# Sixteen-bit halves in an eight-core transformer, GRU, pooling and oscillator kernel

## The chip, the cores and the metric

One Trainium2 chip; the program runs on all 8 of its cores, each with 8 of the 64 batch rows and all of the weights. Nothing is exchanged between cores. The time is that of the slowest core, in device microseconds.

## The reference

Four blocks follow one another, each added to its input (`x` is 64 x 32 x 256, `cond` 64 x 256):

```python
# 1 transformer block, conditioned by cond (16 heads of 128, T = 32)
ada = cond @ ada_w + ada_b                  # shift1, scale1, gate1, shift2, scale2, gate2
x1 = ln(x) * (1 + scale1) + shift1
q, k, v = heads(x1 @ qkv_w + qkv_b)
a = softmax(q k^T / sqrt(128)) v
x_ = x + gate1 * (a @ out_w + out_b)
x2 = ln(x_) * (1 + scale2) + shift2
L0 = x_ + gate2 * (gelu(x2 @ ffn_w1 + ffn_b1) @ ffn_w2 + ffn_b2)
# 2 GRU over the 32 steps, state starts at cond
# 3 eight blocks of 4 steps: blk = sum of rows; keys = rms(blk @ Wk) * w; s = keys . q
#   att = softmax(s) blk;  L2 = layernorm(x + att @ Wo) * gamma + beta
# 4 32 RK4 steps of a coupled oscillator, driven by x:  dq = q - q^3/3 - p + drive + tanh(q) @ J + b
x = x + L0(x); x = x + L1(x); x = x + L2(x); x = x + L3(x)
```

## The kernel before

Features lie on the 128 partitions (two chunks, `KC = 2`), the core's 256 tokens (`TOK`) on the free axis. A product that must keep fp32 accuracy is made of three matmuls: each operand is split into a high part and a rest, and `three` (L410) sums high x high, low x high and high x low in PSUM. In attention and FFN the parts are fp32r (four bytes); in the GRU and the oscillator they are fp16.

Five engines run programs written out by hand and meet at semaphores. The order within an engine is the order of its program, so one wait holds up all that stands behind it.

- **Start.** SyncE's queue loads `x_all`, `cond`, `small`, then the first two of six ada groups (`ADA_FIRST`, 512 KB), then weights. Layer norm 1 is one mean product, `center`, squares, one variance product, `Ln` and `Exp`, over all 256 tokens at a time; chunk 0 of the modulation is VectorE's, chunk 1 GpSimd's (L1556 to L1560).
- **Attention** is four units of four heads (`NU`, `HU`). A unit has two weight slots (`u % 2`); SyncE reloads a slot once its split is through (`load_unit`). ScalarE makes `W_hi` of the next unit, VectorE the rest of chunk 0, GpSimd the rest of chunk 1 (L1573), then GpSimd splits `out_w` (`wosp`), the FFN weights (`fsp`) and `w_ih` (`ihsp`). TensorE runs `project_qk`, `scores`, `project_v` of unit u among `attend` and `head_sum` of unit u - 1. In units 1, 2 and 3 `ada_tiles` (L425) makes one further ada group between the first two projections: GATE1, SCALE2, SHIFT2. Unit 1 waits there for `ld_ada2`, one load of 1 MB for all four remaining groups, which stands in SyncE's queue behind `load_wo(1)`.
- **Idle products** (`keep_busy`, L523) are matmuls on a zero tile, `IDLE[i]` of them at seven places.
- **Layer norm 2 and the FFN** are as norm 1, then eight steps `up`, `down` with ScalarE's Gelu made twice and VectorE's rest `g_lo`.
- **GRU** (L746): 32 steps in which TensorE, ScalarE and VectorE take turns; GpSimd adds the state to the rows and sums the blocks (`blk`).
- **Tail of block 3** (L778 to L803, L1006 to L1023, L1352 to L1405): VectorE closes the last block sum, TensorE makes the last keys, the mean square, scores and the last projections in fp32, one after the other; then pooling, the mean and variance of the rows, and ScalarE's table for the tanh of block 4.
- **Block 4** (L806): 32 steps of four stages, TensorE, VectorE and ScalarE in turns.

Of the kernel before, what the change touches and what calls it, by code (L numbers as in the profile page):

```python
# [14 lines left out]
P = 128  # L15
# [68 lines left out]
IDLE = (25, 14, 16, 24, 18, 48, 16)  # L84
# [16 lines left out]
FILL = 9  # L101

# [34 lines left out]
LAST_STATE = gru_at(T - 1, "h1")  # L137


def build(nc, xT, small, cond, ada_w, qkv_w, out_w, ffn_w1, ffn_w2, w_ih, w_hh, wk, wo, coup, out):  # L140
# [16 lines left out]
    with ctx:  # L157
# [10 lines left out]
        raw, raw_wo, W_hi, W_lo, wo_hi, wo_lo, a_w = row(  # L168
            perm, ("raw", [P, 2, KC, 3, HU * DH], F32), ("raw_wo", [P, 2, HU, D], F32),
            ("W_hi", [P, 2, KC, 3, HU * DH], F32R), ("W_lo", [P, 2, KC, 3, HU * DH], F32R),  # L170
            ("wo_hi", [P, 2, HU, D], F32R), ("wo_lo", [P, 2, HU, D], F32R))
        (ada_sb, xc, sq, rs, x_hi, x_lo, qk, V, Pr, BD, o_hi, o_lo, mx, sm, a_end) = row(
            a_w, ("ada_sb", [P, KC, 6 * D], F32), ("xc", [P, KC, TOK], F32), ("sq", [P, KC, TOK], F32), ("rs", [P, TOK], F32),
            ("x_hi", [P, KC, TOK], F32R), ("x_lo", [P, KC, TOK], F32R), ("qk", [P, HU, 2, TOK], F32),
            ("V", [P, 2, NT, HU * DH], F32), ("Pr", [P, NT * HU, T], F32), ("BD", [P, 2, NT * HU, P], F32),
            ("o_hi", [P, 2, TOK], F32R), ("o_lo", [P, 2, TOK], F32R), ("mx", [P, NT * HU], F32), ("sm", [P, NT * HU], F32))
        f1_hi, f1_lo, f2_hi, f_top = row(
            a_end, ("f1_hi", [P, KC, MLP], F32R), ("f1_lo", [P, KC, MLP], F32R), ("f2_hi", [P, MC, D], F32R))

# [12 lines left out]
        assert r_end <= perm + 2 * slot + HU * D * 4  # L192

# [5 lines left out]
            l_at, ("g_hi", [P, MC, TOK], F32R), ("g_lo", [P, MC, TOK], F32R), ("gel", [P, 2, TOK], F32),  # L199
# [6 lines left out]
        (hp, gi_b, l_end) = row(  # L206
            l_end, ("hp", [P, 2, CB, 3], F16), ("gi_b", [P, 2, T, 2, CB], F16))
# [18 lines left out]
        VB, STAT, IDLE_BANK = (QB[0], KB[0]), SB, KB[1]  # L226
        UP = (0, 1, 2)
        ADA_BANK = {SCALE1: OB[1], SHIFT1: OB[0], GATE1: SB, SCALE2: SB, SHIFT2: SB, GATE2: OB[0]}
        ADA_UNIT = {1: GATE1, 2: SCALE2, 3: SHIFT2}
# [4 lines left out]
        LAST_KEY_BANK, SCORE_BANK, RMS_BANK, MEAN_BANK, VAR_BANK = 5, 6, 0, 1, (3, 2)  # L234
# [22 lines left out]
        gru_pe, gru_act, gru_dve, gru_out, gru_set, blk_s, blk_p, split_s, id_s, gi_dn, gi_hi, gi_part, hh_dn, jsp, eye_s, bhn_s, wom_s, pp0, rk_set, idle_s, first_q, first_k, hh_hi, first_hi, first_v, mod_pool, gi_late, brz_s = (sem(n) for n in (  # L257
            "gru_pe", "gru_act", "gru_dve", "gru_out", "gru_set", "blk_s", "blk_p", "split_s", "id_s", "gi_dn", "gi_hi", "gi_part", "hh_dn", "jsp", "eye_s",
# [95 lines left out]
        def _(sp):  # L354
# [21 lines left out]
            sp.dma_start(ada_sb[:, :, 0:first], ada_w[:, :, 0:first]).then_inc(ld_ada, 16)  # L376
# [32 lines left out]
        def _(pe):  # L409
# [38 lines left out]
            def project_first():  # L448

                hs_ = slice(0, DH)  # L450
                pe.wait_ge(xhi, KC)
                halves = ((QB, 1, first_q), (KB, 2, first_k))
                for t, (banks, kc0, kc1) in enumerate(halves):
# [5 lines left out]
                    for c in range(KC):  # L459
                        pe.wait_ge(xlo, c + 1)  # L460
                        pe.matmul(to, W_hi[:, 0, c, t, hs_], x_lo[:, c, :], start=False, stop=False)
# [19 lines left out]
            def scores(u, h):  # L481
# [3 lines left out]
                if h == 0 and u:  # L485
                    pe.wait_ge(ada_dn, u + 2)
# [46 lines left out]
            stat([x_all[:, c, :] for c in range(KC)], ps[:, STAT, 0:TOK]).then_inc(ln_pe, 1)  # L533
            keep_busy(IDLE[1])
            pe.wait_ge(sqd, KC)
            stat([sq[:, c, :] for c in range(KC)], ps[:, STAT, TOK:2 * TOK]).then_inc(ln_pe, 1)
# [205 lines left out]
            pe.wait_ge(gated, 6)  # L742
# [1005 lines left out]
```

## Time and profile before

| | |
|---|---|
| median of 3 runs (lowest, highest) | 310.26 us (309.45, 311.25) |
| the profiled execution | 309.13 us |
| its spans, core by core | 305.7 to 307.4 us; the page is of core 1, 307.4 us |
| attention with both norms, FFN | 0 to 110 us |
| GRU | 112 to 168 us |
| tail of block 3 | 168 to 181 us |
| block 4 | 181 to 307 us |

The stages are read from the lines of the instructions. A stage's cost is read along the chain of work that ended last; busy shares say little here, as block 4 (41% of the span) is a chain of short instructions whatever the engines' shares are.

### The profile page before, as it was taken

To read this page: it belongs to the slowest core of one execution; us is meant where nothing else is said; L and a number is where in the kernel's file an instruction comes from. 1 tells how busy PE (TensorE), PEld (TensorE's weight loads), DVE (VectorE), ACT (ScalarE), POOL (GpSimd) and SP (SyncE) were. 2 spreads that over 40 slices of the span, in tenths; PEclk is the share of its full clock that TensorE was granted. 3 is DMA by queue.
4 is the path that set the end of the run, shared out by engine and by line. 5 is a ranking of instruction groups with operands and counts; after the bars stand their busy time and mean duration, and the time that the engine had idled before them with its cause. 6 is when DMAs were issued, how large, how long until landed. Compare 5 with 4: busy or idle time off the path is not lost.

```text
span 307.4 us, 11362 instructions; the slowest of 8 cores (305.7 to 307.4 us)
## 1 busy us (share of the span) xinstructions
PE 240.3 (78%) x4357; PEld 215.1 (70%) x4357; DVE 224.2 (73%) x1328; ACT 117.5 (38%) x540; POOL 133.6 (43%) x338
## 2 busy tenths in 40 slices
PE   7893999999999989988998866566666666666664
PEld 6983889898889978878987755455555555555553
DVE  3744367756655566655555469999999999999997
ACT  2662254434216545433335154432333333333331
POOL 3669479959502313232223016533333333333331
PEclk9798599999999995555555555555555555555555
DMA  6999982400000000000000000000000000000000
GB/s 133 305 310 308 337 293 84 158 3 2 0 2 0 2 3 3 2 4 3 2 4 4 0 0 3 3 3 11 3 3 3 11 3 3 3 11 3 3 3 11
DMA packets 5158, 15.72 MB, mean 51 GB/s; under 512 B 1008, under 2 KB 1392, under 8 KB 4976
## 3 DMA queue, kind: packets, MB, share of 16 engines
q1 hardware_dynamic: 5104, 15.00, 15.4%
q8 instruction: 34, 0.56, 0.7%
q14 instruction: 20, 0.16, 0.2%
HBM read 14.74 MB, written 0.26 MB: 49 GB/s over the span
## 4 chain that ended last, share of the span: by engine, by line
DVE 45%; PE 38%; DMA 6%; issue 5%; ACT 3%; POOL 1%; SPq 1%; DVEq 0%; ACTq 0%
PE ps L415 13%; PE ps L693 8%; DVE ps L1423 6%; DMA ada_sb<-ada_w 6%; DVE ps L1428 5%; DVE cubed L1437 4%; DVE th_h L1417 4%; DVE cubic L1433 4%; PE ps L703 2%; PE ps L710 2%; PE ps L507 2%; PE ps L661 2%; PE ps L428 2%; DVE s_p L1478 2%; DVE s_p L1466 2%
## 5 line engine op out<-in xcount | busy, mean ns | idle before, releaser
L811 PE MATMUL ps<-th_h,J_h 128*128 128x8 f16 x2048 | 77.7, 170 | 48.1 <-ACT th_h L1045 47.5
L811 PEld LDWEIGHTS ps<-th_h,J_h 128*128 128x128 f16 x2048 | 66.6, 105 | 59.4 <-ACT th_h L1045 58.3
L1045 ACT ACTIVATE th_h<-ps 128x16 f16<-128x16 f32 x127 | 23.4, 184 | 82.4 <-DVE ps L1423 82.3
L1437 DVE TENSOR_TENSOR_SCAN cubed<-cubic 128x64 f32<-128x64 f32 x128 | 36.3, 284 | 0.0
L693 PE MATMUL ps<-hp,hh_b 128*128 128x8 f16 x768 | 32.9, 170 | 1.6 <-DVE hp L1333 1.4
L1655 POOL TENSOR_TENSOR V__146<-Pp,Kt 128x64 f32<-128x64 f32 x32 | 10.2, 318 | 49.6 <-DVE Pp L1492 49.6
L693 PEld LDWEIGHTS ps<-hp,hh_b 128*128 128x128 f16 x768 | 27.7, 104 | 4.9 <-DVE hp L1333 1.8
L1423 DVE SCALAR_TENSOR_TENSOR ps<-ps,cubed 128x16 f32<-128x16 f32 x127 | 23.4, 185 | 1.1
L1625 POOL TENSOR_TENSOR xtb<-xtb,terms__116 128x16 f32<-128x16 f32 x32 | 7.3, 228 | 38.1 <-DVE terms__116 L1336 38.0
L1428 DVE SCALAR_TENSOR_TENSOR ps<-ps,cubed 128x16 f32<-128x16 f32 x127 | 23.5, 185 | 0.1
L1417 DVE TENSOR_TENSOR th_h<-ps,th_h 128x16 f16<-128x16 f32 x127 | 21.9, 172 | 1.0 <-ACT ps L1047 1.0
L1047 ACT ACTIVATE ps<-ps 128x16 f32<-128x16 f32 x127 | 21.4, 168 | 0.1
L1325 DVE TENSOR_TENSOR_SCAN ps<-chain,ps 128x48 f32<-128x48 f32 x32 | 8.4, 262 | 16.3 <-ACT chain L980 15.3
L1433 DVE SCALAR_TENSOR_TENSOR cubic<-ps,cubed 128x48 f32<-128x48 f32 x96 | 20.1, 209 | 0.0
L415 PE MATMUL ps<-x_hi,W_hi 128*128 128x256 f32 x60 | 19.2, 319 | 0.1
L415 PE MATMUL ps<-x_hi,W_lo 128*128 128x256 f32 x60 | 17.8, 297 | 0.0
L415 PE MATMUL ps<-x_lo,W_hi 128*128 128x256 f32 x60 | 17.7, 295 | 0.0
L526 PE MATMUL ps<-idle 128*128 128x128 bf16 x205 | 15.4, 241 | 1.0 <-DVE idle L1057 1.0
L703 PE MATMUL ps<-hp,hh_b 128*128 128x8 f16 (+1 forms) x256 | 15.9, 180 | 0.0
L1101 DVE TENSOR_SCALAR qk<-ps,vec 128x256 f32<-128x256 f32 x16 | 7.7, 483 | 11.0 <-PE ps L415 10.1
L980 ACT ACTIVATE chain<-ps 128x16 f32<-128x16 f32 x32 | 6.2, 193 | 24.9 <-PE ps L693 24.7
L870 ACT ACTIVATE qk<-ps,vec 128x256 f32<-128x256 f32 x16 | 7.6, 474 | 20.7 <-PE ps L415 19.8
(238 smaller groups left out, 686.4 us busy)
## 6 DMA issues: line engine op xcount, KB each, us to landing
raw<-qkv_w SPq DMA_DIRECT2D x6, 768.0 KB, 11.3
raw_wo<-out_w SPq DMA_DIRECT2D x4, 512.0 KB, 10.8
raw<-qkv_w SPq DMA_DIRECT2D x3, 512.0 KB, 8.1
ada_sb<-ada_w SPq DMA_DIRECT2D x1, 1024.0 KB, 13.1
f_raw<-ffn_w SPq DMA_DIRECT2D x2, 512.0 KB, 8.9
f_raw<-ffn_w SPq DMA_DIRECT2D x1, 1024.0 KB, 6.0
hh<-w_hh SPq DMA_DIRECT2D x1, 768.0 KB, 13.7
ih_raw<-w_ih SPq DMA_DIRECT2D x1, 768.0 KB, 4.8
```

The costliest lines, as they stand in the source:

```text
L415: r = pe.matmul(out_, lhsT, rhs, start=first and i == 0, stop=last and i == n - 1, skip_group_check=skip)
L526: pe.matmul(ps[:, IDLE_BANK, 0:P], idle[:, :], idle[:, :], start=True, stop=True)
L693: r = pe.matmul(gate_sum(gate, t)[:, c, :], hh_b[:, w_, k, ms], hp[:, part, k * B:k * B + B, 2], start=False, stop=part == 1 and k == KC - ...
L703: r = pe.matmul(state_sums(t)[:, 0:n, c * B:c * B + B], hh_b[:, w_, k, ms], hp[:, 0:n, k * B:k * B + B, 2], start=False, stop=w_ == 0 and ...
L811: return pe.matmul(to[:, c * B:c * B + B], J_h[:, w_, kk, c * P:c * P + P], th_h[:, k % 2, part, kk * B:kk * B + B], start=first, stop=las ...
L1045: act.activation(th_h[:, k % 2, 0, :], before, ACT.Tanh).then_inc(rk_act, 1)
L1047: act.activation(th_ps, point, ACT.Tanh).then_inc(rk_act, 1)
L1417: inc(TT(th_h[:, k % 2, 1, :], th_ps if t or k > 1 else th[:, :], th_h[:, k % 2, 0, :], Su))
L1423: inc(STT(before, high_part, scale, wz, M, Ad))
L1428: inc(STT(point, couplings(k), scale, wz, M, Ad))
L1433: inc(STT(places(k + 1), couplings(k).unsqueeze(2).to_broadcast(shape), scale, wz.unsqueeze(2).to_broadcast(shape), M, Ad))
L1437: inc(dve.tensor_tensor_scan(flat(cubed[:, :, :]), factors(k), addends(k), 0.0, M, Ad))
```

## The change

- Attention and FFN operands are fp16 pairs in place of fp32r pairs (`W_hi`, `W_lo`, `x_hi`, `x_lo`, `wo_*`, `o_*`, `f1_*`, `f2_*`, `g_*`): the same number of matmuls, splits and copies, each with a two-byte output.
- Both norms work in halves of 128 tokens: twice as many instructions of half the length, and the second half of an engine's step beside the next engine's first.
- The first ada load is issued from ScalarE's queue. The second is cut: GATE1 (256 KB) stays behind `load_wo(1)`, the other three groups (768 KB) come after `load_unit(3)`, which itself moves ahead of `load_wo(2)`, `hh`, `wk`, `wo`, `cp`. GATE1 is made in unit 2, SCALE2 in unit 3, SHIFT2 after the last head; unit 1 makes none.
- GpSimd splits `J`, `f1` after unit 3's weights and `f2` after the last `out_w`. It gets fp16 pairs of `wk` and the centred `wo` to make during the FFN, and of three block sums in the GRU.
- Idle products: 14 to 2, 24 to 6, 18 to 2, 48 to 22.
- The last keys and projections: what is known ahead of the last state is added up in PSUM beforehand, in fp16; the last state goes in as `hp` pairs, which the GRU's last step now makes. VectorE's last block sum is gone. The means come ahead of the pooling. The squares of the late rows are cut between ScalarE and VectorE and summed, so that one fp32 variance product of 192 columns replaces two. The late root goes behind the table load, and the drive of rows 1 to 7 into the first oscillator step.

```diff
-IDLE = (25, 14, 16, 24, 18, 48, 16)
+IDLE = (25, 2, 16, 6, 2, 22, 16)
-            ("W_hi", [P, 2, KC, 3, HU * DH], F32R), ("W_lo", [P, 2, KC, 3, HU * DH], F32R),
+        W_hi, _ = row(hi_at, ("W_hi", [P, 2, KC, 3, HU * DH], F16))
+        W_lo, _ = row(hi_at + 2 * slot, ("W_lo", [P, 2, KC, 3, HU * DH], F16))
...
-        ADA_UNIT = {1: GATE1, 2: SCALE2, 3: SHIFT2}
+        ADA_UNIT = {2: GATE1, 3: SCALE2}
...                                          # SyncE
-            sp.dma_start(ada_sb[:, :, 0:first], ada_w[:, :, 0:first]).then_inc(ld_ada, 16)
...
             load_wo(1)
-            sp.dma_start(ada_sb[:, :, first:], ada_w[:, :, first:]).then_inc(ld_ada2, 16)
+            for own in (slice(2 * P * GATE1, 2 * P * GATE1 + 2 * P), slice(2 * P * SHIFT2, 12 * P)):
+                sp.dma_start(ada_sb[:, :, own], ada_w[:, :, own]).then_inc(ld_ada2 if own.start == 2 * P * GATE1 else ld_ada3, 16)
+                if own.start == 2 * P * GATE1:
+                    load_unit(3)
+            load_wo(2)
             for dst, src in ((hh, w_hh), (wk_sb, wk), (wo_sb, wo), (cp, coup)):
                 sp.dma_start(dst[:, :, :], src).then_inc(ld_late, 16)
-            load_wo(2)
-            load_unit(3)
             load_wo(3)
...                                          # TensorE
-                if u:
+                if u in ADA_UNIT:
                     pe.wait_ge(soft, at(u - 1, SOFT, "sub"))
-                    if u == 1:
-                        pe.wait_ge(ld_ada2, 16)
+                    pe.wait_ge(ld_ada2 if u == 2 else ld_ada3, 16)
                     ada_tiles(ADA_UNIT[u])
...
+            ada_tiles(SHIFT2)
             keep_busy(IDLE[3])
-            pe.wait_ge(gated, 4)
-            stat([x_all[:, c, :] for c in range(KC)], ps[:, STAT, 0:TOK]).then_inc(ln_pe, 1)
+            for i in range(2):
+                pe.wait_ge(gated, KC + KC * (i + 1))
+                stat([x_all[:, c, half(i)] for c in range(KC)], mean(i)).then_inc(ln_pe, 1)
...
-            pe.wait_ge(blk_s, 1)
-            for i in range(KC * KC):
-                r = block_product(last_key_ps, wk_sb, i, KEY_BLOCKS, NBLK)
-            r.then_inc(l_pe, 1)
+            pe.wait_ge(bh_s, 6)
+            pe.wait_ge(wp_s, 4)
+            known_part(*last_blocks[0])
+            pe.wait_ge(keys_act, 2)
+            known_part(*last_blocks[1])
+            pe.wait_ge(gru_dve, gru_at(T - 1, "h1"))
+            last_state(last_key_ps, wk_p, 1, 0)
+            last_state(last_key_ps, wk_p, 0, 0)
+            pe.wait_ge(gru_dve, gru_at(T - 1, "h2"))
+            last_state(last_key_ps, wk_p, 0, 1).then_inc(l_pe, 1)
...
+            pe.wait_ge(l_dve, 17)
+            pe.matmul(variances(1), ones[:, :], yt2[:, PARTS[1], 0, :], start=True, stop=True).then_inc(l_pe, 1)
...                                          # ScalarE
+            act.dma_start(ada_sb[:, :, 0:first], ada_w[:, :, 0:first]).then_inc(ld_ada, 16)
             act.preload_act_table_set(LOG_EXP)
...
+            log(0)
+            root(0)
+            log(1)
             act.preload_act_table_set(EXP_TANH)
...
+                    if (t, k) == (0, 2):
+                        root(1)
...                                          # GpSimd
+            for i, (into, src) in enumerate(((wk_p, wk_sb), (wo_p, wo_c))):
+                if i:
+                    pool.wait_ge(l_prep, 5)
+                TS(into[:, 0, :, :], src[:, :, :], 1.0, None, M).then_inc(wp_s, 1)
+                pool.wait_ge(wp_s, 2 * i + 1)
+                TT(into[:, 1, :, :], src[:, :, :], into[:, 0, :, :], Su).then_inc(wp_s, 1)
```

## Rows read from the trace of the kernel before

**Rows 1.** The page: span, and granted clock in 40 slices (tenths of full speed).

```profile
span 307.4 us, 11362 instructions; the slowest of 8 cores (305.7 to 307.4 us)
...
PEclk9798599999999995555555555555555555555555
```

**Rows 2.** The chain that ended last, in order: start us, us, what.

```profile
18.26 13.06 DMA ada_sb<-ada_w
31.46 1.85 PE ps L428 x8
33.31 2.76 PE ps L415 x12
...
51.67 1.53 PE ps L415 x12
```

**Rows 3.** Waits from 24.3 to 48.1 us: total us, times, longest us.

```profile
PE ps L428 <- DMA ada_sb<-ada_w: 5.3, 1, 5.3
```

**Rows 4.** Stages: PE, PEld, DVE, ACT, POOL busy; clock; DMA share; GB/s.

```profile
28.00:31.00 3.00, 0.00 (x0) 0.00 (x0) 0.00 (x0) 0.00 (x0) 2.92 (x4) 0.50 0.98 332
...
34.00:38.00 4.00, 4.00 (x33) 3.71 (x33) 1.80 (x5) 1.51 (x3) 1.90 (x2) 0.50 0.99 332
```

**Rows 5.** TensorE in order of time: first products of units 1, 2, 3.

```profile
24.23 0.28 PE L415 MATMUL ps<-x_hi,W_hi 128*128 128x256 f32 x1
...
48.22 0.28 PE L415 MATMUL ps<-x_hi,W_hi 128*128 128x256 f32 x1
...
48.70 0.28 PE L415 MATMUL ps<-x_hi,W_lo 128*128 128x256 f32 x1
...
64.67 0.28 PE L415 MATMUL ps<-x_hi,W_hi 128*128 128x256 f32 x1
```

**Rows 6.** TensorE in order of time: runs of two-byte products.

```profile
94.94 2.84 PE L526 MATMUL ps<-idle 128*128 128x128 bf16 x48
...
111.46 0.21 PE L661 MATMUL ps<-y_hi,ih_hi 128*128 128x80 f16 x1 [0.41 <-DVE y_lo L1284]
...
112.30 0.20 PE L661 MATMUL ps<-y_lo,ih_hi 128*128 128x80 f16 x1
```

**Rows 7.** Order of time at the start, ScalarE.

```profile
10.33 0.63 ACT L895 ACTIVATE W_hi<-raw 128x512 fp32r<-128x512 f32 x1 [1.80 <-DMA raw<-qkv_w]
```

**Rows 8.** Order of time, unit 1: SyncE's issue, GpSimd's splits.

```profile
28.77 1.38 SPq L364 DMA_DIRECT2D raw<-qkv_w  x2
...
37.56 4.21 POOL L1573 TENSOR_TENSOR W_lo<-raw,W_hi 128x512 fp32r<-128x512 f32 x3
```

**Rows 9.** Groups to 115 us: count, busy us, mean ns, idle before.

```profile
L1074 DVE TENSOR_TENSOR xc<-xc,ada 128x256 f32<-128x256 f32 x6 | 2.4, 422 | 0.3 <-ACT sq L836 0.3
...
L1279 DVE TENSOR_TENSOR xtb<-ysc,xo 128x80 f32<-128x80 f32 x2 | 0.4, 292 | 0.0
...
L1570 POOL TENSOR_SCALAR J_h<-cp 128x512 f16<-128x512 f32 x1 | 1.5, 1488 | 4.2 <-DMA cp<-coup 4.2
...
L1576 POOL TENSOR_TENSOR J_h<-cp,J_h 128x512 f16<-128x512 f32 x1 | 1.6, 1636 | 0.0
...
L1614 POOL TENSOR_TENSOR xtb<-ysc,xo 128x176 f32<-128x176 f32 x2 | 1.1, 571 | 9.1 <-DVE ysc L1274 9.1
```

**Rows 10.** Order of time: block 3's tail.

```profile
167.17 0.22 POOL L1623 TENSOR_TENSOR blk_part<-blk_part,xtb 128x16 f32<-128x16 f32 x1
...
168.66 1.89 PE L710 MATMUL ps<-blk,wk_sb 128*128 128x16 f32 x8 [1.20 <-DVE blk L1354]
...
174.71 0.29 DVE L1380 TENSOR_TENSOR s_bp<-ps,s_at 128x128 f32<-128x128 f32 x1 [0.47 <-PE ps L710]
...
176.57 2.65 PE L802 MATMUL ps<-yt,ones 128*128 128x64 f32 x8 [0.98 <-ACT yt L1017]
...
179.72 0.36 ACT L1022 ACTIVATE frs<-frs 128x192 f32<-128x192 f32 x1
...
180.10 1.28 ACT L1023 ACT_TABLE_LOAD   x1
```

More of the change, by code:

```diff
@@ L788, in _ @@
             r.then_inc(l_pe, 1)
-            pe.wait_ge(keys_act, 2)
-            for i in range(KC * KC):
-                r = block_product(proj_ps, wo_c, i, PROJ_BLOCKS, NBLK)
-            r.then_inc(l_pe, 1)
             pe.wait_ge(gru_out, T)
@@ L798, in _ @@
             r.then_inc(l_pe, 1)
-            for i, rows in enumerate(PARTS):
-                pe.wait_ge(l_act, 5 + i)
-                for c in range(KC):
-                    r = pe.matmul(variances(i), ones[:, :], yt2[:, rows, c, :], start=c == 0, stop=c == KC - 1)
-                r.then_inc(l_pe, 1)
+            pe.wait_ge(l_act, 5)
+            for c in range(KC):
+                r = pe.matmul(variances(0), ones[:, :], yt2[:, PARTS[0], c, :], start=c == 0, stop=c == KC - 1)
+            r.then_inc(l_pe, 1)
+            pe.wait_ge(l_dve, 17)
+            pe.matmul(variances(1), ones[:, :], yt2[:, PARTS[1], 0, :], start=True, stop=True).then_inc(l_pe, 1)
             pe.wait_ge(jsp, 2)
@@ L937, in _ @@
             norm(2)
-            high(2)
+            for i in range(2):
+                for c in range(KC):
+                    high(c, i, (modn, 10 + 4 * i + 2 + c + 1))
             act.preload_act_table(ACT.Gelu)
@@ L1160, in _ @@
             center(1)
-            dve.wait_ge(rsd, 1)
-            modulate(0, ((None, M),))
+            for i in range(2):
+                dve.wait_ge(rsd, i + 1)
+                modulate(0, i, None, M)
             dve.wait_ge(ld_small, 32)
@@ L1402, in _ @@
-            step(r)
-            dve.wait_ge(l_prep, 9)
-            dve.wait_ge(l_dve, 16)
-            TT(Dr[:, 0:ROWS, :, :], Dr[:, 0:ROWS, :, :], yt2[:, 0:ROWS, :, :], Ad).then_inc(drv, 1)
+            dve.wait_ge(l_dve, 13)
+            early, late = PARTS
+            n_late = late.stop - late.start
+            step(TT(yt[:, early, :, :], yt[:, early, :, :], awo[:, :, :].unsqueeze(1).to_broadcast([P, ROWS, KC, B]), Ad))
+            for c in range(KC):
+                step(TT(yt[:, late, c, :], yt[:, late, c, :], awo[:, c, :].unsqueeze(1).to_broadcast([P, n_late, B]), Ad))
@@ new lines, in _, with drive @@
+            rk_start()
+            dve.wait_ge(l_dve, 16)
+            TT(yt2[:, late, 1, :], yt[:, late, 1, :], yt[:, late, 1, :], M).then_inc(sq_s, 1)
+            dve.wait_ge(l_act, 6)
+            dve.wait_ge(sq_s, 1)
+            step(TT(yt2[:, late, 0, :], yt2[:, late, 0, :], yt2[:, late, 1, :], Ad))
+            def drive(rows, n):
+                for c in range(KC):
+                    r = STT(yt2[:, rows, c, :], yt[:, rows, c, :], gb[:, c:c + 1], frs[:, rows, :], M, M)
+                step(r)
+                dve.wait_ge(l_dve, n)
+                TT(Dr[:, rows, :, :], Dr[:, rows, :, :], yt2[:, rows, :, :], Ad).then_inc(drv, 1)
@@ L1408, in _ @@
+            dve.wait_ge(l_prep, 9)
+            dve.wait_ge(l_act, 8)
+            drive(slice(0, 1), 18)
             for t in range(T):
```

357 lines of the change are left out of this document (204 added, 153 removed).

## The prediction

> **What bounds the kernel now.** I read the page first: 307.4 us of span, and a granted clock of 9 tenths or more from slice 6 to slice 15, with a hole around the fifth slice, then 5 tenths in the GRU and block 4 [rows 1]. The profiled execution took 309.13 us, 1.13 less than the median of the three runs, 310.26. I sum against the profiled one and add 1.1 at the end. Block 4 and the GRU's 32 steps are nearly untouched, so I read the chain of waits up to 112 us and from 168 to 181 us.
>
> The chain shows one thing that is not work: the second ada load, 13.06 us from its issue at 18.26, which ends when TensorE starts the eight ada products of unit 1 at 31.46 [rows 2]. The waits put a price on it, 5.3 us of an idle TensorE [rows 3]. A second price stands behind it: after the idle stretch the granted clock is 0.50, the lower of the two levels, and it stays there through 34 to 38 us, with TensorE fully busy [rows 4]. Twelve projections took 2.76 us there and 1.53 in unit 2 [rows 2]. Where units begin tells the whole loss: unit 1 starts at 24.23, unit 2 at 48.22, unit 3 at 64.67, so unit 1 took 23.99 and unit 2 16.45 [rows 5]. In unit 2 TensorE is what ends the waits.
>
> **The change, part by part.**
>
> *The start: 0 (0.6 gained to 0.8 lost).* The first ada load leaves SyncE's queue ahead of the weights and shares the DMA engines with `x_all` from the beginning. ScalarE issues it ahead of a table load, with nothing queued behind that is due. But the first projection also needs the first weights, for which ScalarE waited 1.80 us until 10.33 [rows 7], and the bytes up to there are the same. Halves add instructions to GpSimd's chunk of the modulation. What is saved and lost is each below a microsecond.
>
> *fp16 for fp32r.* Splits and copies cost the same, since their sources stay fp32. TensorE's products get shorter: an fp32r product of 256 columns follows the one before by 0.120 us (48.22 to 48.70 in four steps) [rows 5]. Two-byte products stand in the trace at 80 columns (0.84 us for 23 steps, 36.5 ns) and 128 (2.84 for 48, 59 ns with the last one's latency, about 56 without) [rows 6]. The line through 36.5 and 56 gives 109 ns at 256; the same per column as at 80 gives 117. I take 110, near the line, since 128 is the nearest row: 10 ns a product (3 to 11), 15 ns for one of 512 columns.
> Unit 0: 48 products and 12 long ones, 0.65; I take 0.5. Unit 2: 72 and 12, 0.9; I take 0.8. Unit 3 and its tail: 102 and 12, 1.2; I take 1.0, as the last heads wait for ScalarE and VectorE in between. FFN: 96, 0.96.
>
> *The ada products of unit 1.* The stall and the clock's hole go together. What is late next in unit 1 I take from unit 2: 16.45, less the head sum that unit 1 does not have (6 x 0.12 = 0.7), less the ada products, which unit 1 no longer makes (1.85 at the lower level [rows 2], about 0.9 at the full one), less 66 x 10 + 12 x 15 ns = 0.84 for fp16: 14.0. The other engines do not get faster, so I add 0.3. 23.99 - 14.3 = 9.7 gained (8.7 to 10.5).
> What hides the rest: GATE1 is a quarter of the load, stands at the same place in the queue and is due only in unit 2, near 39 us. The queue's next issue, `load_unit(3)`, now waits for unit 1's splits (about 25 us, for it stood at 28.77 behind `load_wo(2)` before [rows 8]); `load_wo(2)`, `hh`, `wk`, `wo` and `cp` stand behind that wait, and the first of their users, GpSimd's split of `out_w` 2, waits for a head sum of unit 2 anyway. GpSimd's splits of unit 2 came at 37.56, after a wait of 4.2 us for `cp` and the 1.5 us of `J_h` [rows 8, 9]. Both now stand in unit 3, so they come at about 32 to 36 us, ahead of unit 2's start near 38. If a load is late there, TensorE stands still again; that is a rival below.
>
> *Norm 2 in halves: 0.7 (0 to 1.2).* Six steps hand over to the next engine. A VectorE instruction of 256 columns takes 422 ns, one of 80 takes 292 [rows 9], so one of 128 about 330: each hand-over comes 0.1 us earlier, and the second half runs beside. The idle products are 48 of 56 ns on the path before the FFN's first product [rows 6]; 22 end earlier, and the rests of `x` decide. SHIFT2's products and 6 idle ones stand where 24 idle ones stood, beside VectorE's gate.
>
> *GpSimd's new pairs.* By the rows of `J_h`, 1488 and 1636 ns, the two pairs of `wk` and `wo` take 6.3 us, behind `wo_c`; GpSimd had waited 9.1 us there for the late rows [rows 9]. 2 us of cover are left, so they cost nothing themselves (up to 3 us if VectorE and GpSimd slow one another). I take 0.35 off the FFN's gain for `g_lo` beside them: 0.6 (-2.4 to 1.0).
>
> *The tail: 2.2 (1.2 to 2.8).* The last keys began at 168.66 and took 1.89 us [rows 10]. Now GpSimd's last block pair must be there, two instructions after 167.39 of 0.22 to 0.45 us each [rows 10], about 168.2; then 36 fp16 products at up to 36.5 ns [rows 6], until about 169.4: 1.2 gained. The last projections stood between the scores and `s_bp` at 174.71 and ended its wait; they are now ahead, and ScalarE's Exp comes 0.15 earlier. The variances took 2.65 us in eight records of which the last four are of 192 columns [rows 10]; two of these go and the early ones no longer hold them up, 1.1. The late root, 0.36, goes behind the table load that lasts until 181.38 [rows 10]. Against it stand VectorE's square, sum and early oscillator instructions, 0.6. The GRU's last step gets one scan and one difference, which stand beside the known parts.
>
> Sum: 0.5 + 9.7 + 0.8 + 1.0 + 0.7 + 0.6 + 2.2 = 15.5. 309.13 - 15.5 = 293.6, and with 1.1 **294.8**.
>
> **The rivals.**
>
> *Other engines set the pace* once the stall is gone, and fp16 gives nothing: 0.5 + 0.84 + 0.8 + 1.0 + 0.6 = 3.7 less, 298.5. For it: VectorE and GpSimd split as much as before. Against: in unit 2 TensorE waits for next to nothing.
>
> *The clock falls ahead of the FFN*, as 18 and 48 idle products became 2 and 22. The hole shows the price: 1.53 became 2.76, a factor of 1.8. Seven microseconds at the lower level, as from 31.46 on, cost 3.1: 297.9. Against: gaps there stay near a microsecond, and the hole came after 5.3.
>
> *The stall only moves*, to unit 2 or 3, behind a load or a split that is now late: 5.3 and some 3 for the clock, 303. Against: every load but `hh` to `wo` 3 keeps its place or comes earlier.
>
> *The two-byte products draw a lower granted clock while all cores run them.* Units 1 to 3, the norm and the FFN are some 72 us; a quarter of them at the lower level costs 18 x 0.8 = 14.4: 309.2, no change. Against: slices 6 to 14 read 9 throughout [rows 1], with TensorE filled by fp32r products of the same count. The Trainium skill (TensorE: Matmul & The Clock Gate, Part 1) says that a current limit takes a die to 13/16 of its clock soon after three of its cores run dense matmuls; by that figure the 72 us would take 16.6 more, an estimate, and the time would be 311. The trace of before does not show that state under dense products; by it the chance is small.
>
> *Slower:* the start loses 12 of its idle products, the clock drops there as in the second slice (7) [rows 1] and does not come back until unit 1 has ended. Units 0 and 1, some 23 us, then take 0.8 more each: 18.6, so 313.4. It decides from 15.5 / 0.8 = 19 us of work at the lower level on. Against: before, the third slice is back at 9 with unit 0's products, and these stay.
>
> **How the numbers follow.** A measurement of this kernel tells some 0.5% (1.6 us) from no change. Chances: forecast 0.71 (292 to 298 by the bounds above), other engines 0.12, clock ahead of the FFN 0.07, moved stall 0.04, lower clock 0.03, slower 0.03. Faster than 308.7: 0.94; within 0.5%: 0.03; slower: 0.03. The range reaches from the unknown costs at their good end, 291.8, over the second and third rival to 300.
>
> **What the profile would show.** TensorE without a wait for ada and a granted clock of 1.00 from 16 us to the end of the FFN; unit 2's first projection near 38 us; project after project in steps of 0.110; the FFN's end near 97, the first GRU step 13 us earlier than before; the table load of block 4 ending some 2.2 us less after the last GRU step than before; GRU and block 4 of unchanged length. The forecast is wrong where a hole in the clock, a TensorE wait over 1 us in units 1 to 3, or GpSimd's late rows coming after the FFN's end show.

## The result, and the profile after

The changed kernel takes **295.56 us** (median; 295.47 to 296.04) where the kernel before took 310.29 beside it: a ratio of 0.953, 95% interval 0.950 to 0.956. That is 0.8 us above the forecast and inside its range. The profiled execution took 295.47 us; its page is of core 1, as it was before.

The page of the kernel after (span, busy time of each engine, granted clock), which answers to [rows 1]:

```profile
span 293.7 us, 11366 instructions; the slowest of 8 cores (290.7 to 293.7 us)
...
PE 227.7 (78%) x4331; PEld 194.1 (66%) x4331; DVE 228.4 (78%) x1354; ACT 119.5 (41%) x552; POOL 136.9 (47%) x351
...
PEclk9689999999999965555555555555555555555555
```

The hole in the fifth slice has gone. The dip of the second slice now takes in the third. Stages of core 1 (columns as in [rows 4]); the last two are the windows of [rows 4]:

```profile
9.00:10.00 1.00, 1.00 (x9) 1.00 (x9) 0.05 (x1) 0.00 (x0) 0.36 (x1) 0.79 0.94 299
10.00:11.00 1.00, 1.00 (x7) 1.00 (x6) 0.80 (x4) 0.98 (x2) 0.40 (x1) 0.50 1.13 299
14.00:15.00 1.00, 1.00 (x13) 1.00 (x11) 1.00 (x4) 1.00 (x3) 0.83 (x4) 0.50 0.93 307
28.00:31.00 3.00, 2.62 (x50) 1.93 (x49) 2.81 (x8) 2.69 (x6) 2.92 (x3) 1.00 0.55 158
34.00:38.00 4.00, 4.00 (x40) 2.38 (x39) 2.47 (x5) 1.42 (x4) 1.76 (x2) 1.00 0.95 254
```

TensorE is busy where it stood still, at the upper level; but at 10 and at 14 us it is at the lower one. TensorE of core 1 in order of time: the ada products and idle products of the start, the first projection, and the first products of units 1, 2 and 3, which answer to [rows 5]:

```profile
8.83 2.93 PE L447 MATMUL ps<-cnd,ada_sb 128*128 128x8 f32 x16 [0.85 <-DMA vec<-small]
11.61 4.00 PE L545 MATMUL ps<-idle 128*128 128x128 bf16 x36
15.40 0.63 PE L477 MATMUL ps<-x_hi,W_hi 128*128 128x256 f16 x2
...
25.20 0.27 PE L434 MATMUL ps<-x_hi,W_hi 128*128 128x256 f16 x1
...
39.27 0.27 PE L434 MATMUL ps<-x_hi,W_hi 128*128 128x256 f16 x1
...
39.60 0.27 PE L434 MATMUL ps<-x_hi,W_hi 128*128 128x256 f16 x1
...
54.50 0.27 PE L434 MATMUL ps<-x_hi,W_hi 128*128 128x256 f16 x1
```

Three products from 39.27 to 39.60: steps of 0.110. From such starts and ends, core 1 of both profiled executions (us):

| piece | before | after | difference | predicted |
|---|---|---|---|---|
| to the first projection | 13.41 | 15.40 | +2.0 | 0 |
| unit 0 | 10.82 | 9.80 | -1.0 | -0.5 |
| unit 1 | 23.99 | 14.07 | -9.9 | -9.7 |
| unit 2 | 16.45 | 15.23 | -1.2 | -0.8 |
| unit 3 and its tail, to the last head sum | 24.36 | 23.73 | -0.6 | -1.0 |
| norm 2, to the FFN's first product | 8.65 | 7.19 | -1.5 | -0.7 |
| FFN | 12.17 | 12.21 | 0 | -0.6 |
| FFN's end to ScalarE's table load behind the GRU | 58.03 | 58.55 | +0.5 | 0 |
| from there to the table load of block 4 | 12.22 | 9.73 | -2.5 | -2.2 |
| the rest (block 4) | 127.3 | 127.8 | +0.5 | 0 |
| sum | | | -13.7 | -15.5 |

The difference of the sums, 1.8 (0.8 of the medians), is a loss of 2.0 at the start with misses of 0.2 to 0.8 on both sides beside it. The two starts are one draw each: over the eight cores the first projections begin at 12.06 to 13.90 before and at 10.97 to 15.40 after. ScalarE in block 3's tail, which answers to [rows 10]: the late root now stands behind the table load.

```profile
165.47 0.42 ACT L1079 ACTIVATE frs<-ps,eps_t 128x192 f32<-128x192 f32 x1 [0.40 <-PE ps L849]
165.91 1.28 ACT L1088 ACT_TABLE_LOAD   x1
...
167.34 0.36 ACT L1083 ACTIVATE frs<-frs 128x192 f32<-128x192 f32 x1
```

### The profile page after: what moved, and what is told of

Same layout as the page of the kernel before. It is cut to its first block, busy times and chain, and to the rows that moved or that the text cites. A ratio compares the mean times of both kernels' runs of the same rounds, so it can differ in the third digit from the quotient of the medians.

```text
span 293.7 us, 11366 instructions; the slowest of 8 cores (290.7 to 293.7 us)
## 1 busy us (share of the span) xinstructions
PE 227.8 (78%) x4331; PEld 193.9 (66%) x4331; DVE 228.5 (78%) x1354; ACT 118.9 (40%) x552; POOL 137.6 (47%) x351
## 3 DMA queue, kind: packets, MB, share of 16 engines
HBM read 14.74 MB, written 0.26 MB: 51 GB/s over the span
## 4 chain that ended last, share of the span: by engine, by line
DVE 49%; PE 38%; issue 5%; ACT 4%; DMA 2%; POOL 1%; SPq 0%; DVEq 0%; POOLq 0%
PE ps L434 13%; PE ps L716 8%; DVE ps L1512 7%; DVE ps L1517 6%; DVE cubed L1526 5%; DVE th_h L1506 4%; DVE cubic L1522 4%; DMA vec<-small 2%; PE ps L726 2%; PE ps L526 2%; PE ps L684 2%; DVE s_p L1568 2%; DVE BD L1205 2%; DVE s_p L1556 2%; DVE Pp L1582 2%
## 5 line engine op out<-in xcount | busy, mean ns | idle before, releaser
L434 PE MATMUL ps<-x_hi,W_hi 128*128 128x256 f16 x60 | 16.4, 274 | 0.1
L434 PE MATMUL ps<-x_lo,W_hi 128*128 128x256 f16 x60 | 16.4, 273 | 0.0
L434 PE MATMUL ps<-x_hi,W_lo 128*128 128x256 f16 x60 | 16.4, 273 | 0.0
L1792 POOL TENSOR_TENSOR mm__150<-cubic 128x16 f32<-128x16 f32 x32 | 7.9, 246 | 14.6 <-DVE cubic L1549 14.6
L1769 POOL TENSOR_TENSOR U__139<-Dr,V__149 128x48 f32<-128x48 f32 x32 | 9.2, 286 | 11.2 <-DVE Dr L1490 8.7
L938 ACT ACTIVATE o_hi<-ps,vec 128x256 f16<-128x256 f32 x16 | 7.5, 473 | 16.2 <-PE ps L526 16.2
## 6 DMA issues: line engine op xcount, KB each, us to landing
f_raw<-ffn_w SPq DMA_DIRECT2D x1, 1024.0 KB, 15.4
```

What stands on the lines that cost most here:

```text
L434: r = pe.matmul(out_, lhsT, rhs, start=first and i == 0, stop=last and i == n - 1, skip_group_check=skip)
```

## The experiments

The kernel before took 309.3 to 310.1 us beside these runs, so ratios are what is compared; the stages behind attention are read from rows, which agree on the eight cores within 0.05 us for the norm, the FFN and the tail in nearly every run, and within 0.25 for the GRU and block 4. The yardstick is the kernel after, run once more on the chip that ran most of them (e7_after); the runs with GpSimd's order, with `out_w` 0 later and with the norm's idle products ran on two others.

> The kernel after, unchanged, on this chip, as the yardstick for the others of this call: 0.950 to 0.956 of before. By the clock theory some of its cores have the hole in the granted clock between 9 and 16 us and others not, those with the hole end their attention 1.5 to 2.5 us later, and the run's time is that of the slowest. By the rival (a cause that is the same on all cores) all cores begin the first projection within 1 us.

Measured: 294.27 us (293.18 to 295.4), ratio 0.951 (0.948 to 0.953). In its profile no core has the deep hole (the lower level lasts to 13.5 us at most), and first projections begin between 10.85 and 13.95; in the first profile of the same kernel, between 10.97 and 15.40.

### What brought unit 1's 9.9 us

The first run moves the ada products alone.

```diff
-        ADA_UNIT = {1: GATE1, 2: SCALE2, 3: SHIFT2}
+        ADA_UNIT = {2: GATE1, 3: SCALE2}
...
+            ada_tiles(SHIFT2)
             keep_busy(IDLE[3])
```

> The kernel before, with one part of the change alone: the ada products one unit later (GATE1's in unit 2, SCALE2's in unit 3, SHIFT2's after the last unit); loads, fp32r, norms and tail as before. Theory: the stall of 5.3 us, the clock's hole behind it and the ada products in unit 1 are 9.7 - 0.84 = 8.9 us of the gain; SHIFT2's products give some tenths back after the last unit. 300.4 to 301.6 where the kernel before takes 309.3 to 310.3 (a ratio of 0.968 to 0.974). Rival 'the stall only moves': GATE1's products wait in unit 2 or other loads do in unit 1, 303 or more (over 0.977). Rival 'most of the gain is not the stall's': 304 or more.

Measured: 309.93 us, ratio 1.002 (1.001 to 1.003). Nothing is gained in the time. Unit 1 is free of its wait, and TensorE stops ahead of unit 3 instead, for 3.07 to 5.05 us. Attention ends at 84.9 to 89.0 us on the eight cores, where it ended at 87.3 to 89.0: some cores gain, the slowest do not. Core 0, one of the two slowest:

```profile
60.47 0.55 PE L415 MATMUL ps<-x_hi,W_hi 128*128 128x256 f32 x1 [5.05 <-issue]
```

The wait has no releaser in the view. Part of what unit 3 multiplies is made by GpSimd, here on the same core:

```profile
45.84 1.05 POOL L1518 TENSOR_SCALAR f_hi<-f_raw 128x1024 fp32r<-128x1024 f32 x1 [4.04 <-DMA f_raw<-ffn_w]
46.97 2.85 POOL L1525 TENSOR_TENSOR f_lo<-f_raw,f_hi 128x512 fp32r<-128x512 f32 x2
49.77 1.50 POOL L1518 TENSOR_SCALAR f_hi<-f_raw 128x1024 fp32r<-128x1024 f32 x1
51.36 2.53 POOL L1525 TENSOR_TENSOR f_lo<-f_raw,f_hi 128x512 fp32r<-128x512 f32 x2
53.86 1.05 POOL L1518 TENSOR_SCALAR wo_hi<-raw_wo 128x1024 fp32r<-128x1024 f32 x1
54.99 2.94 POOL L1525 TENSOR_TENSOR wo_lo<-raw_wo,wo_hi 128x512 fp32r<-128x512 f32 x2
57.89 3.71 POOL L1576 TENSOR_TENSOR W_lo<-raw,W_hi 128x512 fp32r<-128x512 f32 x3
```

It waits 4 us for an FFN weight, splits two of them and `wo` 2, and only then makes the low parts of unit 3's weights, whose second third is needed at unit 3's start: it ends at 60.37, and TensorE starts at 60.47. In the kernel before the same row stood here (core 1):

```profile
56.73 4.67 POOL L1573 TENSOR_TENSOR W_lo<-raw,W_hi 128x512 fp32r<-128x512 f32 x3
```

The second of its three instructions ends at 60.16, and unit 3 began at 64.67 [rows 5]: 4.5 us of slack (3.4 to 4.5 on the eight cores), under a gain of 9. So the next two runs add GpSimd's order to the ada products, and make it alone.

```diff
-                if u == 2:
+                if u == NU - 1:
                     pool.wait_ge(ld_late, 64)
                     TS(J_h[:, 0, :, :], cp[:, :, :], 1.0, None, M)...
...
                     for k, src in ((1, f1_raw1), (0, f1_raw0)):
                         pool.wait_ge(ld_ffn1[k], 16)
                         split(f1_hi[:, k, :], f1_lo[:, k, :], src[:, :], fsp)
```

(`J_h` and the f1 splits stand behind `W_lo` in unit 3; f2's goes behind the loop.)

> The kernel before, with two parts of the change and no more: the ada products one unit later, as in the run with that part alone, and GpSimd's splits in order of need (J_h and the two f1 splits behind unit 3's W_lo instead of behind unit 2's, f2 after wo 3). Loads as before. That run showed that with the ada products moved alone TensorE stands still for 3.5 to 5 us ahead of unit 3, where it stood still for 5 ahead of unit 1, while GpSimd, late by its 4 us wait for an f1 load and by two f1 splits, makes unit 3's W_lo. Theory 'two paths side by side': the ada stall and GpSimd's order each hide the other, and both parts together bring what I gave to the ada products alone: 300.4 to 301.6 where before takes 309.4 (0.971 to 0.975), no TensorE wait over 1 us ahead of unit 3. Rival: the loads' order is needed too, as unit 3's weights stand behind hh, wk, wo and cp in the queue; a wait of 1 to 4 us stays in unit 2 or ahead of unit 3, 303 to 307.

> The kernel before, with GpSimd's splits in order of need alone; the ada products stay in unit 1. Theory 'two paths side by side': the ada stall in unit 1 stays with its 5 us and the hole in the clock, and the order brings nothing by itself: 308.8 to 309.8. Rival: the order is what brings the gain and the ada products nothing: 300.4 to 301.6.

Measured: both parts 302.46 us, ratio 0.975 (0.974 to 0.977); the order alone 310.71, ratio 1.003 (1.001 to 1.004). With the order alone TensorE waits as before, 5.31 us for ada's load until 31.59 on core 1. The order is not free: unit 3 and its tail take 25.2 on every core of that run, 24.4 on every core before. With both, GpSimd has unit 3's low parts done 5.7 us ahead of TensorE (core 0, GpSimd and then TensorE):

```profile
47.00 4.23 POOL L1572 TENSOR_TENSOR W_lo<-raw,W_hi 128x512 fp32r<-128x512 f32 x3
51.20 1.93 POOL L1575 TENSOR_SCALAR J_h<-cp 128x512 f16<-128x512 f32 x1
```

```profile
56.94 0.28 PE L415 MATMUL ps<-x_hi,W_hi 128*128 128x256 f32 x1
```

Each part alone brings nothing, both together 7.6 us: the two paths stood side by side. The loads' new order is not needed for it. On core 1 of this run unit 1 takes 24.02 to 38.84, 14.8 us; attention ends 8.9 earlier than before on that core, as expected. The time is 0.9 above the expected one: the kernel before took 0.7 more on this chip than the 309.4 that the expectation went by (the ratio is at the upper edge of what was expected, 0.975), and core 0 began at 13.68 and then waited 1.0 in unit 0.

### The start

```diff
-            act.dma_start(ada_sb[:, :, 0:first], ada_w[:, :, 0:first]).then_inc(ld_ada, 16)
...
             sp.dma_start(vec[:, :], small).then_inc(ld_small, 16)
+            sp.dma_start(ada_sb[:, :, 0:first], ada_w[:, :, 0:first]).then_inc(ld_ada, 16)
```

> The kernel after, with the first ada load back on SyncE's queue, behind vec and ahead of the first weights. The first projection begins 2.0 us later than before the change (15.40 instead of 13.41). Theory 1: the load on ScalarE's queue shares the DMA engines with vec from the start, vec lands 4.3 us later after its issue (7.09 instead of 2.8) and the ada products, the modulation and the first projection follow it. Then vec takes about 3 us again, the ada products begin at 8.4 to 8.5, and the first projection at 13.4 to 15.0, by how much of the rest is clock; time 293.6 to 295.0. Theory 2: the missing idle products let the granted clock fall ahead of the ada products, which is nearly all of the loss. Then vec lands earlier, but the first projection begins at 15.0 or later, and the time is 295.1 to 295.6.

```diff
-IDLE = (25, 2, 16, 6, 2, 22, 16)
+IDLE = (25, 14, 16, 6, 2, 22, 16)
```

> The kernel after, with 14 idle products in place of 2 between the mean and the variance of the first norm, as before the change. Theory 2 (clock): the granted clock is near 0.95 again from 10 to 11 us, the 16 ada products take 1.9 us in place of 2.93, the first projection begins at 13.4 to 14.4, time 293.6 to 294.6. Theory 1 (the load): the ada products still wait for vec until 8.8; the idle products lie in a wait, nothing else changes, first projection at 15.2 to 15.6, time 295.3 to 295.9.

Measured: the old queue 295.15 us, 0.954 (0.953 to 0.956); the old idle products 293.94, 0.950 (0.949 to 0.951). TensorE of core 1 with the old queue, then one of its stages (TensorE, weights, VectorE, ScalarE, GpSimd; clock):

```profile
8.39 3.31 PE L448 MATMUL ps<-cnd,ada_sb 128*128 128x8 f32 x16 [1.12 <-DMA ada_sb<-ada_w]
11.55 4.00 PE L546 MATMUL ps<-idle 128*128 128x128 bf16 x36
15.35 0.46 PE L478 MATMUL ps<-x_hi,W_hi 128*128 128x256 f16 x2
```

```profile
10.00:11.00 1.00, 1.00 (x6) 1.00 (x6) 0.85 (x4) 0.78 (x2) 0.44 (x1) 0.50 0.98 301
```

And with the old idle products, core 1:

```profile
8.56 1.95 PE L447 MATMUL ps<-cnd,ada_sb 128*128 128x8 f32 x16 [0.63 <-DMA vec<-small]
10.37 2.29 PE L545 MATMUL ps<-idle 128*128 128x128 bf16 x36
12.63 0.39 PE L477 MATMUL ps<-x_hi,W_hi 128*128 128x256 f16 x2
```

```profile
10.00:11.00 1.00, 1.00 (x17) 1.00 (x17) 0.97 (x5) 0.90 (x2) 0.82 (x2) 1.00 1.04 326
```

The queue is not it: with the load back on SyncE's the hole stays, on three cores of eight. With 14 idle products, ahead of a wait of the same kind, the clock of core 1 stays up and its first projection begins 2.8 us earlier. Over all profiles of this study: in seven of kernels with 2 idle products there, 12 of 56 cores begin the first projection later than 14.5 us; in seven with 14, none of 56. Four of these seven are kernels with fp32r and whole norms, where the latest core begins at 14.50; in the three that differ from the kernel after by a repair or two it is none of 24, the latest at 13.79. With 14, too, the clock is at the lower level for a while on 20 of 56 cores, but is up again by 15.5; with 2 it is so on 32, and on the 12 late ones the clock is up again only at 15.4 to 17.3. All 12 are among the 24 cores with 2 idle products whose ada products begin later than 8.0 us; with 14 that is so on 32 cores, and none is late. The length of the wait does not decide: with the old queue core 3 waited 0.03 us and began at 15.61, core 6 waited 1.28 and began at 12.60. So it is a matter of chance for each core and execution, and the time is that of the slowest of eight. By the medians on one chip the repair gives only 0.3 us (293.94 against 294.27), which their intervals do not separate. A floor hides the rest: attention ends at 75.1 to 76.9 us on every core of the two profiles of the kernel after that began before 14 us, however early, since unit 1's weights land at 17 to 19 us.

### fp16's own share

```diff
-        W_hi, _ = row(hi_at, ("W_hi", [P, 2, KC, 3, HU * DH], F16))
+            ("W_hi", [P, 2, KC, 3, HU * DH], F32R), ...
```

(and so for the other high and low parts, at their old places in memory)

> The kernel after, with fp32r in place of fp16 in attention and FFN (the layout of the weights in memory as before the change), all else as after. Theory: TensorE sets the pace of the units and a product of 256 columns takes 120 ns in place of 110: unit 0 0.5 longer, units 1 and 2 0.8 each, unit 3 and its tail 1.0, the FFN 0.2 to 1.0: 298.6 to 299.5. Rival 'other engines set the pace': products go at 120 ns in a row, but the units begin at the same times within 0.3 us, 295.5 to 296. Rival 'the fp16 parts bring most of it through something else than the products' pace', such as lighter traffic for VectorE and GpSimd: over 300.

Measured: 299.48 us, ratio 0.968 (0.967 to 0.970), 5.2 above the yardstick. TensorE of core 1, unit 2 and the first product of unit 3:

```profile
37.90 0.28 PE L434 MATMUL ps<-x_hi,W_hi 128*128 128x256 f32 x1
...
38.26 0.28 PE L434 MATMUL ps<-x_hi,W_hi 128*128 128x256 f32 x1
...
54.02 0.28 PE L434 MATMUL ps<-x_hi,W_hi 128*128 128x256 f32 x1
```

By rows of core 1 units 1 and 2 take 14.83 and 16.12 (0.8 and 0.9 more), unit 3 and its tail 25.19 (1.5 more), the FFN 12.47 (0.3 more); unit 0 takes at least 0.6 more on cores that begin together (10.70 from 13.4 on, against 10.06 and, in the yardstick, 9.96). That is 4.0. The rest of the 5.2 is read from no row; the slowest core began at 15.29 here, the latest of the yardstick at 13.95. Products follow in steps of 0.120 again. TensorE sets the pace; the rival that fp16 gives nothing has fallen.

### The FFN and GpSimd's pairs

VectorE in the FFN of the kernel after, and GpSimd beside it:

```profile
92.94 0.93 DVE L1330 TENSOR_TENSOR g_lo<-gel,g_hi 128x256 f16<-128x256 f32 x1 [0.89 <-ACT g_hi L1002]
94.25 0.42 DVE L1330 TENSOR_TENSOR g_lo<-gel,g_hi 128x256 f16<-128x256 f32 x1 [0.38 <-ACT g_hi L1002]
95.56 1.18 DVE L1330 TENSOR_TENSOR g_lo<-gel,g_hi 128x256 f16<-128x256 f32 x1 [0.89 <-ACT g_hi L1002]
```

```profile
92.44 1.15 POOL L1704 TENSOR_TENSOR wk_p<-wk_sb,wk_p 128x512 f16<-128x512 f32 x1
93.56 1.67 POOL L1702 TENSOR_SCALAR wo_p<-wo_c 128x512 f16<-128x512 f32 x1
95.31 1.15 POOL L1704 TENSOR_TENSOR wo_p<-wo_c,wo_p 128x512 f16<-128x512 f32 x1
```

```diff
+            pool.wait_ge(wosp, NU)
+            TS(wk_p[:, 0, :, :], wk_sb[:, :, :], 1.0, None, M).then_inc(wp_s, 1)
...
             pool.wait_ge(gated, 6)
...
+                if t == 5:
+                    TS(wo_p[:, 0, :, :], wo_c[:, :, :], 1.0, None, M).then_inc(wp_s, 1)
```

> The kernel after, with GpSimd's pairs of wk and wo moved out of the FFN: wk's into GpSimd's 10 us of idle time ahead of the FFN, wo's into steps 5 and 7 of the GRU. Theory: the pairs slow VectorE's g_lo beside them (0.42 us becomes 0.85 to 1.18), and the FFN loses by that the 0.6 to 0.9 us that shorter products should give. Then each g_lo takes 0.42 (0.85 at most beside GpSimd's other work), the FFN takes 11.3 to 11.6 us in place of 12.2, the time is 294.6 to 295.0. Rival: the FFN goes at the pace of its products or of ScalarE's gelu whatever g_lo takes: 12.1 to 12.2, time 295.5. Against both: wk's pair stands beside norm 2 on VectorE and wo's beside the GRU; should they slow those by as much, the time is 295.5 with a shorter FFN.

Measured: 294.81 us, ratio 0.953 (0.951 to 0.954), which does not differ from the yardstick; two cores of its profile began at 14.6. The rows are clear on all cores: the FFN takes 11.41 to 11.45 us in place of 12.17 to 12.21, norm 2 the same 7.19 with `wk`'s pair ahead of it, and the GRU 0.34 more with `wo`'s in it. The same `g_lo`, free of the pairs (core 4):

```profile
92.77 0.42 DVE L1330 TENSOR_TENSOR g_lo<-gel,g_hi 128x256 f16<-128x256 f32 x1 [0.89 <-ACT g_hi L1002]
94.08 0.42 DVE L1330 TENSOR_TENSOR g_lo<-gel,g_hi 128x256 f16<-128x256 f32 x1 [0.89 <-ACT g_hi L1002]
95.39 0.43 DVE L1330 TENSOR_TENSOR g_lo<-gel,g_hi 128x256 f16<-128x256 f32 x1 [0.89 <-ACT g_hi L1002]
```

The pairs had eaten the whole of fp16's gain in the FFN, 0.76 us. The slowed rows lie beside GpSimd's subtractions; the one beside its copy took 0.42. In both slowed rows the subtraction began first, and `g_lo` ends 0.28 us behind its end (93.87 behind 93.59, 96.74 behind 96.46). GpSimd's subtractions themselves take 1.15 us in either place. The Trainium skill (Trainium Architecture — The Big Picture, What this means for kernel authors) says that VectorE and GpSimd share a pair of ports by an exclusive lock; these rows agree in that `g_lo` is held until the subtraction is through, but the copy held up nothing.

### Norm 2: halves or idle products

```diff
-IDLE = (25, 2, 16, 6, 2, 22, 16)
+IDLE = (25, 2, 16, 24, 18, 48, 16)
```

> The kernel after, with the idle products around the second norm as before the change: 24 in place of 6 ahead of the mean, 18 in place of 2 ahead of the variance, 48 in place of 22 ahead of the FFN. From the last head sum to the FFN's first product it is 7.19 us on every core, 8.65 before the change. Theory: it is the idle products that stood on the path; at 56 ns each the 24 end 0.6 us after the gated x is there, the 18 put the variance another 0.4 later, and with the 48 behind them the FFN begins at 8.4 to 8.8 again; the halves alone bring 0 to 0.3. Time 1.2 to 1.6 more than the kernel after. Rival: the halves bring it, TensorE has 0.92 us of wait ahead of the FFN in which idle products are hidden: 7.2 to 7.6, time 0 to 0.4 more.

Measured: 296.2 us, ratio 0.958 (0.956 to 0.960). The norm takes 8.37 to 8.38 on every core, just under what the theory gave. Its TensorE, core 0:

```profile
78.45 1.50 PE L545 MATMUL ps<-idle 128*128 128x128 bf16 x24
79.78 1.11 PE L441 MATMUL ps<-x_all,ones 128*128 128x128 f32 x8
80.73 1.17 PE L545 MATMUL ps<-idle 128*128 128x128 bf16 x18
81.73 1.11 PE L441 MATMUL ps<-sq,ones 128*128 128x128 f32 x8
82.68 0.96 PE L447 MATMUL ps<-cnd,ada_sb 128*128 128x8 f32 x8
83.50 2.84 PE L545 MATMUL ps<-idle 128*128 128x128 bf16 x48
86.17 0.27 PE L434 MATMUL ps<-x_hi,f_hi 128*128 128x256 f16 x1
```

No gap is left: idle products end where each next step begins. Of 1.46 us that the norm lost, 1.18 are idle products. The other 0.28 are the halves, less what SHIFT2's products behind the last head sum cost (8.88 in place of 8.65 in the runs with the ada products moved). The time rose by 1.9 against the yardstick, more than the 1.2 to 1.6 expected, and the rows up to the FFN's end give less, 0.8 to 1.1: the FFN takes 11.83 to 12.08 here, as GpSimd's pairs begin 0.1 to 0.4 earlier in it and two of the `g_lo` beside them take 0.63 and 0.89 in place of 0.93 and 1.18. The rest is not shown by any row; the slowest core began at 14.74.

### The late root

```diff
             log(1)
+            root(1)
             act.preload_act_table_set(EXP_TANH)
...
-                    if (t, k) == (0, 2):
-                        root(1)
```

> The kernel after, with the root of the late rows ahead of the table load of block 4 again, right behind their logarithm, in place of inside block 4's first step. Theory: the 0.36 us of the root stand on the path between the last GRU step and block 4, which takes them back whole: table load ending 0.3 to 0.4 us later after the last GRU step, time 0.3 to 0.4 more than the kernel after. Rival: the root inside the first step of block 4 costs there what it saved ahead of it, 0 to 0.1.

Measured: 295.02 us, ratio 0.953 (0.951 to 0.955), not separable from the yardstick. From the one table load to the other it is 10.11 us on all cores in place of 9.72, the 0.39 of the theory; but block 4 then takes 127.5 in place of 127.7 (means of eight cores), so that about 0.2 is left. Both sides had a part of it.

### Two repairs together, and a third

```diff
-IDLE = (25, 2, 16, 6, 2, 22, 16)
+IDLE = (25, 14, 16, 6, 2, 22, 16)
...
+            TS(flat(wk_p[:, 0, :, :]), flat(wk_sb[:, :, :]), 1.0, 0.0, M, Ad).then_inc(wp_s, 1)
```

> The kernel after with two repairs together: 14 idle products between mean and variance of the first norm, and GpSimd's pairs of wk and wo out of the FFN (wk's into the idle time ahead of norm 2's end, wo's into steps 5, 7 and 8 of the GRU); the copies of both pairs in the two-operation form on flat operands that the kernel uses for ih_hi, in place of the one-operation form. Theory: the slowest core's start gains 1.5 to 2, the FFN 0.76, the GRU gives 0.1 to 0.3 of it back: 2.1 to 2.6 less than the kernel after on the same chip, and the copy takes 0.5 to 0.9 us in place of 1.67. Rival for the copy: one-operation and two-operation forms cost the same per column, 1.6 us. Rival for the sum: with the clock at full level the slowest core is set by the landing of unit 1's weights, so that the start gives under 1: 1.2 to 1.5 less.

Measured: **293.03 us** (292.79 to 293.52), ratio 0.947 (0.945 to 0.949): 1.2 us below the kernel after on the same chip, and a spread of 0.7 in place of 2.2. It beats both kernels, by what the rival for the sum gave: the start is set by the weights' landing once the clock is up. Groups of GpSimd's copies (count, busy us, mean ns, idle before):

```profile
L1684 POOL TENSOR_SCALAR wk_p<-wk_sb 128x512 f16<-128x512 f32 x1 | 1.1, 1053 | 0.0
L1751 POOL TENSOR_SCALAR wo_p<-wo_c 128x512 f16<-128x512 f32 x1 | 0.6, 618 | 0.1
```

In the kernel after these two took 1672 and 1673 ns at other places; at these same places, in the run with the pairs moved in the old form, 1923 and 1501. The form with two operations on flat operands takes 55 and 41% of that.

```diff
             load_unit(1)
-            load_wo(0)
             load_unit(2)
+            load_wo(0)
             load_wo(1)
```

> The kernel with the two repairs (14 idle products, pairs out of the FFN), with the load of out_w 0 behind unit 2's weights in SyncE's queue instead of ahead of them. With the clock up, the cores that start early wait in unit 0 for ScalarE, which waits 1.2 to 2 us for unit 1's weights (landing at 17 to 19.4). Theory: out_w 0, issued 1.2 us behind them, shares the DMA engines with them; without its 0.5 MB they land up to 1 us earlier, and attention ends 0.3 to 0.8 earlier on these cores: 292.2 to 292.8 where the two repairs alone take 293.0. Rival: the queue serves its loads in order, they land when they did, 293.0; or out_w 0 is then late for GpSimd, whose split of it stands ahead of unit 2's W_lo: over 293.5.

Measured: 294.16 us, ratio 0.950 (0.948 to 0.952), slower than without it in the median, at the edge of the intervals. The rival held, on both counts. ScalarE's waits for unit 1's weights end at 17.54 and 19.41 on core 0 (17.04 and 18.91 without; the second one at 18.5 to 19.9 on the eight cores, 18.3 to 19.4 without), so nothing landed earlier; and GpSimd waits for `out_w` 0, with unit 2's low parts behind that. Attention ends at 77.0 in the mean of the cores, 76.0 without; that GpSimd's wait is what costs it is argued from this row:

```profile
28.58 1.04 POOL L1605 TENSOR_SCALAR wo_hi<-raw_wo 128x1024 f16<-128x1024 f32 x1 [4.51 <-DMA raw_wo<-out_w]
```

The Trainium skill (DMA: Bandwidth & Descriptors, Queues, rings and completion order) says that on each DMA engine descriptors are consumed in the order of the queue's ring; by that rule `out_w` 0, issued behind unit 1's weights, is not served ahead of them, and the trace agrees: with that load moved away they landed no earlier.

## Why the prediction was right, and where it was wrong

- **Unit 1, 9.7: 9.9 came.** The length was right, taken from unit 2 less what unit 1 does not do. Its cause was not: I put it down to the ada products, and took GpSimd's new order for a mere cover. The run with the ada products alone gives nothing, so the number holds because the change has both parts, and not for the reason that I gave. "The stall only moves" was priced at 303; that run shows it at 309.9, as unit 3's wait and its clock's hole cost the slowest cores as much as unit 1's did. I argued against it with loads that keep their places; what would have been late was a split in GpSimd's queue, with 3.4 to 4.5 us of slack that the trace of before shows.
- **fp16, 110 ns: 109 to 110 came**, by the line through two shorter two-byte products (which gives 108; I wrote 109). The sum was near: 4.0 by the run with fp32r, where I gave 3.7. Splits cost the same on ScalarE (0.62 us) and VectorE (0.68), as I gave; GpSimd's subtraction of 512 columns went from 1.28 to 1.15. In unit 3 fp16 gives 1.5 and 0.6 arrived; with fp32r and GpSimd's new order that piece takes 25.2, in this run, with the two parts alone and with the order alone, against 24.4 before. So 0.8 is the price of the new order there, a term that I had at nothing.
- **The start, 0: 2.0 lost on core 1.** This is the step that failed. I gave the idle products' loss to a rival with 18.6 us of cost, deciding from 19 us at the lower level on, and to the forecast nothing; it is a loss of 2 to 3 on some cores, and ends with unit 0's first products: on the late cores the clock is back at 15.4 to 17.3 us. My reason against the rival (unit 0's products stay) is what bounds it. In the medians on one chip the loss is 0.3 and not clear of the noise.
- **Norm 2, 0.7: 1.5.** The mechanism was named, the size off: I put 22 idle products at the rests of `x`, but 16 and 18 others stood on the path too.
- **FFN, 0.6: 0.** The doubt that I named came true: GpSimd's pairs slow `g_lo`. I took 0.35 for it; 0.76 came.
- **The tail, 2.2: 2.5.** The keys are ready 1.2 us behind the last scan (156.36 to 157.54) in place of 2.6, and 1.0 comes between the pooling and the table load, where the variances and the late root are. Two terms that I had at nothing gave 1.0 back: block 4 0.5, of which the root inside it is 0.2, and the GRU 0.5, in which one late step takes 2.05 us in place of 1.72 and the hand-over from the FFN 0.15 more.
- **The signs that I named.** A hole in the clock did show, at the start. No TensorE wait of core 1 in units 1 to 3 was longer than 0.63 us. The first GRU step came 12.1 us earlier, not 13. GpSimd's late rows begin 2.4 us behind the FFN's end, but 2.3 behind it before the change too, so that sign could not tell.
- **The other rivals.** The clock did not fall ahead of the FFN. The granted clock of core 1 was 1.00 in all windows shown from 28 us on, and 9 in the page's slices 4 to 14, with two-byte products on all cores. The 13/16 of the Trainium skill (TensorE: Matmul & The Clock Gate, Part 1) would have shown as 0.81; the trace does not agree.

## What to carry to other kernels

Before a stall is credited with its whole length, read the slack of every other engine's queue at the next place where they meet: here 4.5 us of slack made a gain of 9 into none until the second queue was put in order too. A removed idle product is not only its own time: ahead of a wait it can leave the clock down behind it, on some cores and in some executions, and the slowest of eight cores pays. An engine that is off the path may still slow the one on it; put its work where that one is waiting.

## What was not expected of the hardware

- The lower clock at the start is a draw for each core: the same kernel shows it on two cores of one profile and, as deep, on none of another. A wait of 0.85 us behind 2 idle products led to 0.50 within a microsecond, one of 0.63 behind 14 did not.
- A late load can have the same price. In the profile with the old idle products core 4 waited 1.98 us in unit 0 for weights, its clock was 0.50 from 23 to 26 us, and it ended attention at 79.5 where the others end at 75.5 to 76.5.
- GpSimd's copy of 512 columns took 1.5 to 1.9 us with one operation on three-dimensional operands and 0.6 to 1.1 with two on flat ones; which of the two differences does it was not tried.
- A small load got slower when another engine's queue was busy beside it. `vec` lands 2.2 to 4.1 us after its issue where ada's first load goes out on SyncE's own queue (all cores of five profiles), and 4.1 to 7.2 where ScalarE issues that load (nine profiles). It cost little here, as it lands 0.2 to 0.9 us behind ada's own load.
